# Grouped 1x1 convolution with GELU on eight cores: first loads in pairs of tiles, rows of 32 KB

### Which function is being tuned?

```python
def _L0_conv_ref(x, wc):              # x (8, 512, 128, 128) f32, wc (4, 128, 128) f32
    CB = 4
    CD = 128
    B, C, H, W = x.shape
    xr = jnp.transpose(x, (0, 2, 3, 1)).reshape(B, H, W, CB, CD)
    out = jnp.einsum('bhwij,ijk->bhwik', xr, wc)
    out = out.reshape(B, H, W, C).transpose(0, 3, 1, 2)
    return jax.nn.gelu(x + out, approximate=False)
```

### What was edited?

The input of a core is now one flat tensor. Its first part holds six pairs of tiles, each with 128 rows of 8,192 columns (32 KB), and its second part the four single tiles 12 to 15, as they were. SyncE fills the 12 slots with six DMAs of 4 MB, one semaphore each, where it issued twelve of 2 MB. TensorE waits for a pair before its even tile. Stores and the second filling are as before.

```diff
+PAIR = 2
+PAIRS = SLOTS // PAIR
+SINGLES = TILES - SLOTS
+PAIRED = C * SLOTS * WIDE
...
-    x = nc.dram_tensor("x", [TILES, C, WIDE], fp32, kind="ExternalInput").ap()
+    x = nc.dram_tensor("x", [C * COLUMNS], fp32, kind="ExternalInput").ap()
+    x_pairs = x[:PAIRED].rearrange("(p c n) -> p c n", p=PAIRS, c=C)
+    x_singles = x[PAIRED:].rearrange("(s c n) -> s c n", s=SINGLES, c=C)
...
-            def load(t):
-                sp.dma_start(slots[:, t % SLOTS, :], x[t]).then_inc(tile_loaded[t], DMA)
+            def load_pair(p):
+                sp.dma_start(slots[:, p * PAIR:(p + 1) * PAIR, :].rearrange("c t n -> c (t n)"),
+                             x_pairs[p]).then_inc(pair_loaded[p], DMA)
...
-            for t in range(SLOTS):
-                load(t)
+            for p in range(PAIRS):
+                load_pair(p)
             for t in range(EMPTIED):
                 store(t)
-            sp.wait_ge(tile_loaded[TILES - 2], DMA)
+            sp.wait_ge(single_loaded[SINGLES - 2], DMA)
...
-                pe.wait_ge(tile_loaded[t], DMA)
+                if t >= SLOTS:
+                    pe.wait_ge(single_loaded[t - SLOTS], DMA)
+                elif t % PAIR == 0:
+                    pe.wait_ge(pair_loaded[t // PAIR], DMA)
...
-                        act.dma_start(slots[:, u % SLOTS, :], x[u]).then_inc(tile_loaded[u], DMA)
+                        act.dma_start(slots[:, u % SLOTS, :], x_singles[u - SLOTS]).then_inc(single_loaded[u - SLOTS], DMA)
```

9 lines of the change are left out of this document (6 added, 3 removed).

### Where does the old version spend its time?

The page is one execution under the profiler, slowest core; times in us unless marked ns, Lnnn a source line. Parts: engine busy times, 40 slices in busy tenths (PEclk is TensorE's granted clock), DMA queues, the critical chain, the costliest instruction groups (busy, mean ns, idle before and its releaser), DMA issues.

```text
span 202.9 us, 968 instructions; the slowest of 8 cores (201.4 to 202.9 us)
## 1 busy us (share of the span) xinstructions
PE 136.1 (67%) x256; PEld 57.2 (28%) x256; DVE 78.4 (39%) x64; ACT 68.8 (34%) x65; POOL 0.2 (0%) x4
## 2 busy tenths in 40 slices
PE   0069999999999999999999200019999997000000
PEld 0024444444444444444444000004444442000000
DVE  0006665656556465565656300002655656000000
ACT  0006645455454544545455400001455454200000
POOL 0000000000000000000000000000000000000000
PEclk9999988888888888888888755556888888555555
DMA  5999999999999999999999994999999999999993
GB/s 185 312 317 313 362 339 326 339 339 346 352 371 317 338 357 417 400 355 349 358 355 352 355 333 145 271 291 287 339 329 426 339 358 358 362 339 346 362 349 161
DMA packets 4756, 67.23 MB, mean 331 GB/s; under 512 B 528, under 2 KB 656, under 8 KB 656
## 3 DMA queue, kind: packets, MB, share of 16 engines
q1 hardware_dynamic: 4032, 58.72, 82.3%
q10 hardware_dynamic: 720, 8.45, 13.6%
HBM read 33.62 MB, written 33.55 MB: 331 GB/s over the span
## 4 chain that ended last, share of the span: by engine, by line
PE 67%; DMA 11%; another core or an unknown queue 4%; DVE 1%; ACT 1%; issue 0%; ACTq 0%; DVEq 0%
PE products L93 67%; DMA slots<-x 6%; DMA weights<-wc 5%; DVE slots L105 1%; ACT slots L120 1%; DVEq L104 0%; ACTq L119 0%; ACTq L115 0%; ACTq L113 0%
## 5 line engine op out<-in xcount | busy, mean ns | idle before, releaser
L93 PE MATMUL products<-slots,weights 128*128 128x512 f32 x256 | 136.1, 704 | 35.2 <-DMA slots<-x 23.4
L105 DVE TENSOR_TENSOR slots<-products,slots 128x1024 f32<-128x1024 f32 x64 | 78.4, 1225 | 94.2 <-PE products L93 94.2
L120 ACT ACTIVATE slots<-slots 128x1024 f32<-128x1024 f32 x64 | 67.5, 1057 | 87.9 <-DVE slots L105 87.9
L93 PEld LDWEIGHTS products<-slots,weights 128*128 128x128 f32 x256 | 57.2, 225 | 113.0 <-issue 113.0
L120 ACT ACT_TABLE_LOAD x1 | 1.3, 1283 | 17.0 <-DVE slots L105 17.0
L35 POOL MEMSET const-bfloat16-1.0<- 128x1 bf16 x1 | 0.1, 102 | 0.0
L35 POOL MEMSET const-uint8-127<- 128x1 uint8 x1 | 0.1, 101 | 0.0
L35 POOL MEMSET const-float32-0.0<- 128x1 f32 x1 | 0.1, 99 | 0.5 <-issue 0.5
L35 POOL MEMSET const-float32-1.0<- 128x1 f32 x1 | 0.1, 98 | 0.0
## 6 DMA issues: line engine op xcount, KB each, us to landing
out<-slots SPq DMA_DIRECT2D x16, 2048.0 KB, 41.2
slots<-x SPq DMA_DIRECT2D x12, 2048.0 KB, 43.5
slots<-x ACTq DMA_DIRECT2D x4, 2048.0 KB, 21.6
weights<-wc ACTq DMA_DIRECT2D x1, 64.0 KB, 10.5
```

Source lines behind the costliest of these rows:

```text
L93: last = nc.tensor.matmul(products[:, n % PSUM_SLOTS, bank:bank + BANK], weights[:, :], cells(t, k * CHUNK + bank, BANK), start=True, stop ...
L105: nc.vector.tensor_tensor(cells(t, k * CHUNK, CHUNK), products[:, n % PSUM_SLOTS, :], cells(t, k * CHUNK, CHUNK), ADD).then_inc(sum_ready, 1)
L120: nc.scalar.activation(cells(t, k * CHUNK, CHUNK), cells(t, k * CHUNK, CHUNK), GELU).then_inc(gelu_ready, 1)
```

### How long did it take before?

| what | value |
|---|---|
| median of 3 runs | 205.9 us (205.64 to 206.38) |
| the profiled execution's own time | 204.69 us |
| its span on the slowest core | 202.9 us (cores: 201.4 to 202.9) |
| PE busy | 136.1 us, 67% of the span |
| VectorE (DVE) busy | 78.4 us, 39% |
| ScalarE (ACT) busy | 68.8 us, 34% |
| queue q1 (SyncE's loads and stores) | 4032 packets, 58.72 MB, 82.3% of 16 engines |
| queue q10 (weights and tiles 12 to 15) | 720 packets, 8.45 MB, 13.6% of 16 engines |
| HBM traffic | 33.62 MB read, 33.55 MB written, 331 GB/s |

### Faster or slower?

The kernel now needs 0.68% more time.

The changed kernel took 207.39 us (median of 5 runs, 206.60 to 208.01), the kernel before 205.90 us beside it (205.28 to 206.38). The ratio is 1.0068 with a 95% interval of [1.0047, 1.0089]: slower by 0.7%, about 1.4 us. Timed again in a later session, where the kernel before took 205.31 us, the change took 206.13 us, ratio 1.0037 [1.0019, 1.0055]. The two intervals overlap, and together they span a loss of 0.2% to 0.9%.

A forecast was written before the change was run, and what follows sets the result against it. The prediction took the DMA engines to bound the kernel, moving the same bytes. A start 6.5 us later against 8.58 us of slack summed to zero, giving 205.8 us, range 204.0 to 207.6.

The forecast's parts named there:

- within 0.3%: Whole kernel: the outcome of a time within 0.3% of the kernel before, chance 0.46; faster had 0.25, slower 0.29.
- price for slower: Whole kernel: about 207.5 us if weights land after 21 us and second loads leave 1 to 3 us late; slower 0.29.
- The forecast start: First matrix product: waits for a 4 MB pair and the weights, so starts at 18 or 19 us, 6 to 7 later.
- the forecast 122: Last GELU of tile 11: ends at about 122 us with products 6.5 us later, still before the store landing at 124.
- the sum: Start of products against ScalarE's wait before the second loads: +6.5 us against 8.58 us of slack, zero net.
- 8.58 us of slack: ScalarE's wait from the end of tile 11's last GELU at 115.42 us until the seventh store landed at 124.00.
- The strongest way to slower: Weights land after 21 us behind 32 KB rows, tile 11's GELU ends past 125, second loads leave 1 to 3 us late.
- the 64.5 us: First loads: taken as their slowest landing, so a later first store, queued behind them, costs nothing.
- the rate: First loads, 80 us: half as many rows might cost the engines 1% less, giving back 0.8 us; gain capped near 2 us.
- the idle stretch: DMA engines from 121 to 127 us, half idle at shares 0.51 and 0.52: claimed to stay in either case.

### Why was the prediction right or wrong?

The prediction said no change, 205.8 us with a range of 204.0 to 207.6. The kernel took 207.39 us: inside the range, but clearly slower where "within 0.3%" was called likeliest. The prediction's price for slower, 207.5 us, is close to that, but it belonged to a path that did not happen (second loads held up by late weights), so the agreement is luck. In what follows, "the mean engine" is the mean of the 16 landing events of one DMA, averaged over the eight cores; two pairs of traces were taken, before and after the change in the same session each.

**Right: the products start late, and it costs next to nothing.** The forecast start was 18 to 19 us; it was 18.4 to 19.7 us on the eight cores. The GELU of tile 11 ended at 124.4 us on the slowest core, 2.4 us later than the forecast 122, since the products started 7.9 us later than before, where the sum had 6.5, and needed 102.27 us for the twelve tiles against 101.11. So nearly all of the 8.58 us of slack was used up, and on two cores the GELU ended 0.2 and 0.7 us after the landing of the seventh store. Even that cost nothing: the second loads were issued 0.12 us after the landing on every core of both kernels, on those two while the GELU was still running, since ScalarE's program asks for the store alone before it issues them. With the products of the kernel before held back to 19.66 us and its DMAs untouched, the ratio was 0.997 [0.994, 1.000], in a session with more slack. With the early start given back to the changed kernel, by loading the first pair in two halves, it was still slower than before, 1.0029 [1.0006, 1.0052]. The strongest way to slower that was named, late weights that hold up the second loads, did not happen: they left at 123.7 us before and at 123.6 us after, averaged over the cores. One reading in this step was off and changed nothing: the 64.5 us given as the slowest landing of a first load is its time from issue, and it landed at 82 us; the later first store still came behind it.

**Wrong: the step that failed is the rate.** The prediction said that the same bytes move on DMA engines that are full anyway, and let longer rows only make them cheaper, by 1%. That the rows also lie elsewhere in HBM it put at nothing, without a reason. In fact the engines stayed full and moved less: 329 to 338 GB/s from 18 to 82 us on the eight cores, against 343 to 349. This term, put at 0 to -0.8 us, was +0.7 us at the mean engine (second pair of traces) to +1.6 us (first pair) by the end of the first loads, and 1.2 to 2.5 us at the end of the kernel. The loss of the medians is 0.8 to 1.5 us.

**The cause, as far as shown, is where the rows lie in HBM.** The change altered three things at once: the size of a DMA, the size of a packet, and the distance between the rows of neighbouring partitions, 16 KB before and 32 KB after. With twelve DMAs of 2 MB and short rows, and only the placement of the change, the kernel was already slower, 1.0049 [1.0020, 1.0078]. With short rows taken out of 192 KB rows it was 1.0031 [1.0015, 1.0047], where the change itself had 1.0037 in the same session. With the old placement, the kernel with late products was at 0.997 [0.994, 1.000], and one with 4 MB DMAs of short rows at 1.002 [0.9991, 1.0048]. These differences are small: the 0.997 belongs to a kernel from which 1.000 was expected, so 0.3% may also lie between two programs with the same DMAs. What carries the reading is that all four kernels with other placements that loaded at the full rate were slower, and neither of the two with the old one clearly was. The four share a mark: their 16 engines advance evenly. Between the first and the last engine at the end of the first loads lie 1.4 to 2.4 us in them, averaged over the cores, and 3.8 to 5.5 us with the old placement. Single cores overlap (up to 3.1 us in the one group, down to 2.1 us in the other). Whether long rows or 4 MB DMAs add a cost of their own stays open: both kernels meant to tell for the rows ran at 250 us against another limit, and the interval of the 4 MB one holds 1.000 and a good part of the loss.

**Why the placement costs is not shown; evenness at the hand-over is argued from the traces, and one run speaks against it.** In the kernel before, fast engines finish their loads at 77 us and go on to stores, while the slowest loads until 81.7. In that mixture the eight cores move 382 to 413 GB/s (75 to 85 us), more than the roughly 340 of loads alone (20 to 75 us) or the roughly 353 of stores alone (88 to 118 us). Even engines pass from loads to stores together and get 352 to 370. Averaged over the cores, that is 3.99 against 3.63 MB in these 10 us; 0.36 MB is 1.0 us at 350 GB/s. Up to 0.13 MB of it may be booking, if the trace counts a packet where it starts (16 engines with 8 KB more counted ahead each). The kernel with short rows out of 192 KB rows, with short packets and so without that doubt, is 0.4 us behind at the first store in its trace, and all of it arises at this hand-over. For the change, 0.7 of its 1.0 us by the first store fall there in the second pair of traces (0.3 us behind at tile 9, 1.0 at the first store); in the first pair more is lost earlier (already 1.3 us behind at tile 9), and that part has no explanation.

A measure without the doubt about booking is the time from the mean landing of tile 9 to that of the first store. It is 17.4 to 17.6 us in the three traces of kernels with the old placement and 2 MB DMAs, and 17.7 to 18.6 us in those with another placement. But the kernel with 4 MB DMAs, short rows and the old placement took 17.9 us with the most uneven engines of all (5.5 us). It moved 378 GB/s in the hand-over, no more than the even kernel with 2 MB DMAs in the new placement (380), and within it the two most even cores ended first (201.3 and 201.5 us against 205.9 to 208.7; one trace, of a run 1.6 us above its median). So evenness goes with the loss in most kernels, but that it causes the loss is not shown.

**Wrong: the idle stretch does not stay.** The prediction kept the half-idle 121 to 127 us in either case. The loads of tiles 12 to 15 wait for the last engine's part of the seventh store, which lands at the same time (123.6 and 123.5 us). Before, the fast engines had run dry by then (shares 0.51 and 0.52 on the slowest core, 0.84 and 0.79 averaged over the eight); after, they were still storing (1.04 and 1.16, averaged 1.06 and 0.98). One could expect this to give the deficit back. It did not: from the mean landing of the seventh store to that of tile 12 it took 14.0 us before and 14.3 after, and in 124 to 126 us a 16 KB store packet took 1.34 us on average against 0.70 (1.20 against 0.80 in the second pair of traces). The stretch was filled with slower packets, and the lag stayed, 1.8 us ahead of it and 2.1 us behind it.

### What carries over to other kernels?

A change that makes rows longer also changes where they lie in memory; test the placement alone, with the old transfer size, before the size is blamed. When the loss is under 1%, test several placements: here a kernel with unchanged DMAs came out 0.3% off too. In a kernel bound by DMA, read when the mean of the engines is through a stage and not only the last one: the last one set every wait here and did not move, while the time did. Long rows beside small transfers on another queue also delay those: 64 KB of weights took 18.4 us beside rows of 32 KB and not 10.5, while beside 4 MB DMAs with rows of 16 KB they took 12.6 us averaged over the cores (10.7 and 17.8 us in the other two). Look for slack before paying for that.

### What did the runs show of the hardware that was not expected?

- Eight cores that mix loads and stores moved 382 to 413 GB/s each over 10 us, against 338 to 343 over 55 us of loads alone. The Trainium skill ("HBM Reference", "Specifications (TRN2)") gives about 358 GB/s for each core when both of a pair stream; by this trace that is not a ceiling for a mixture over 10 us.
- The first loads put on 64 partitions at a time fell from about 340 to 210 GB/s with all 16 engines busy; a 4D read in interleaved order fell to the same 210.
- The weights' transfer took 10.5 us beside 16 KB packets and 18.4 us beside 32 KB packets, where the mean packet of the first loads (20 to 75 us) took 0.77 and 1.57 us. In the two kernels of 250 us the weights' packets had started ahead of the 32 KB ones, and the weights landed at 3.1 to 4.0 us. The Trainium skill ("DMA: Bandwidth & Descriptors", "Queues, rings and completion order") says that an engine takes turns between queues packet by packet. The growth to 1.75 times beside packets of twice the size agrees with that.
- A DMA that ScalarE issues does not wait for the end of the activation ahead of it: on one core of the changed kernel the second loads left 0.58 us before that GELU had ended; the program waits there for the store alone.
